# Mixture of experts on one core: the routing products of the later 52 tiles move from ahead of the expert loop to behind its first seven units

## The diff under test

The 52 routing products are issued inside the expert loop, eight behind each of the units 0 to 6 (four behind the last). Their results go to the second bank of `po`, which the output sum of chunk 1 uses from unit 14 on, and no longer to `p3`. VectorE's routing steps begin at unit 8, from unit 11 on two behind each unit, and ScalarE's exponential for them moves behind the silu of unit 9.

```diff
     TURN_AT = 2 * NG + 8
+    PER_UNIT = 8
+    REST_OUT = 8
...
-            return (po[0:MT, 0, 0:E * FIRST], p3[0:MT, 2, 0:E * REST])[part].rearrange("p (t e) -> p t e", e=E)
+            return (po[0:MT, 0, 0:E * FIRST], po[0:MT, 1, 0:E * REST])[part].rearrange("p (t e) -> p t e", e=E)
...
                 turn_weights(0).then_inc(S["wt_turned"], 1)
-                pe.wait_ge(S["lo_loaded"], 32)
-                for T in range(FIRST, NT):
-                    route(T)
                 pe.wait_ge(S["w_out"], 6)
...
                         pe.wait_ge(S["hid_ready"], n - 2)
-                    if n == 2:
-                        pe.wait_ge(S["exp_in"], 2)
...
-                    if g == 0 and i < 4:
-                        pe.wait_ge(S["wt_out"], 1 if i < 3 else 2)
+                    if g == 0 and i == 1:
+                        pe.wait_ge(S["exp_in"], 2)
+                    if g == 0 and i == 3:
+                        pe.wait_ge(S["wt_out"], 2)
...
                         down((n - 2) // NG, (n - 2) % NG)
+                    if n == 0:
+                        pe.wait_ge(S["lo_loaded"], 32)
+                        pe.wait_ge(S["wt_out"], 1)
+                    for T in range(FIRST + PER_UNIT * n, min(FIRST + PER_UNIT * (n + 1), NT)):
+                        route(T)
...
-                act.wait_ge(S["exp_in"], 2)
-                nc.scalar.activation(P[:, FIRST:NT, :], Q[:, FIRST:NT, :], ACT.Exp).then_inc(S["exp_out"], 1)
                 for n in range(NG * NCHUNK):
...
                     nc.scalar.activation(sg[:, n % 3, :], p1[:, n % 3, 0:MC], ACT.Silu).then_inc(S["silu_done"], 1)
+                    if n == REST_OUT + 1:
+                        act.wait_ge(S["exp_in"], 2)
+                        nc.scalar.activation(P[:, FIRST:NT, :], Q[:, FIRST:NT, :], ACT.Exp).then_inc(S["exp_out"], 1)
...
-                for step in range(2):
-                    route(1, step)
-
...
-                    if n + 2 < ROUTE:
-                        route(1, n + 2)
+                    if n == REST_OUT:
+                        route(1, 0)
+                        route(1, 1)
+                    if 2 <= 2 * (n - REST_OUT - 2) + 2 < ROUTE:
+                        route(1, 2 * (n - REST_OUT - 2) + 2)
+                        route(1, 2 * (n - REST_OUT - 2) + 3)
```

## The program it belongs to

```python
probs = jax.nn.softmax(flat @ router_w.T, axis=-1)
tp, ti = jax.lax.top_k(probs, TOPK)
tp = tp / (jnp.sum(tp, axis=-1, keepdims=True) + 1e-09)
weights = jnp.sum(tp[..., None] * jax.nn.one_hot(ti, NE, dtype=flat.dtype), axis=1)
out = jnp.zeros_like(flat)
for e in range(NE):
    hh = jax.nn.silu(flat @ w1[e].T) * (flat @ w3[e].T)
    out = out + weights[:, e:e + 1] * (hh @ w2[e].T)
return x + out.reshape(Bx, Tx, Cx)
```

## The kernel as it stood

| | |
|---|---|
| time, median of 3 | 3732.97 us |
| profiled execution, its own time | 3731.01 us |
| its span | 3729.1 us |
| mean granted TensorE clock | 0.917 |
| TensorE matmul busy | 3012.1 us (81%) |
| VectorE busy | 2567.4 us (69%) |
| ScalarE busy | 2124.1 us (57%) |
| GpSimd busy | 691.5 us (19%) |

### Profiler output for the unedited kernel

How to read it: one execution, slowest core, us unless ns; L and a number is a source line. 1 busy time by engine, 2 the same in 40 slices (tenths; PEclk the granted TensorE clock), 3 DMA queues, 4 the chain that set the end, 5 groups by cost and what they waited for, 6 DMA issues and landing times. The chain is left out here.

```text
span 3729.1 us, 52319 instructions
## 1 busy us (share of the span) xinstructions
PE 3012.1 (81%) x18466; PEld 1452.6 (39%) x18467; DVE 2567.4 (69%) x4557; ACT 2124.1 (57%) x4320; POOL 691.5 (19%) x728
## 2 busy tenths in 40 slices
PE   4549999999999999965888888879996887671585
PEld 4324433433343344423333333343323754460453
DVE  3629999899999999976878777544442443393596
ACT  2129999899989889964556566623332230220343
POOL 0320121111111111113000000044441001105553
PEclk9979999999999999987899999969997899875898
DMA  2051111111211111103000000063324132370112
GB/s 51 1 128 26 23 23 33 35 23 23 48 41 24 23 32 26 23 14 100 8 8 12 11 8 9 7 142 76 74 64 114 42 70 52 92 167 19 34 32 63
DMA packets 125433, 167.88 MB, mean 45 GB/s; under 512 B 88024, under 2 KB 99929, under 8 KB 117361
## 3 DMA queue, kind: packets, MB, share of 16 engines
q1 hardware_dynamic: 109408, 152.88, 18.3%
q10 hardware_dynamic: 10545, 6.23, 0.6%
q0 software_dynamic: 5248, 5.71, 0.6%
HBM read 86.55 MB, written 40.19 MB: 34 GB/s over the span
## 5 line engine op out<-in xcount | busy, mean ns | idle before, releaser
L1131 DVE TENSOR_REDUCE att_NM<-att_ring 128x1 f32<-128x1024 f32 x1024 | 1181.8, 1213 | 101.9 <-PE att_ring L922 98.8
L999 ACT ACTIVATE att_ring<-att_ring,att_NM 128x1024 f32<-128x1024 f32 x1024 | 1113.9, 1088 | 115.3 <-DVE att_NM L1131 113.9
L920 PE MATMUL att_ring<-att_q,att_k 64*128 64x512 f32 x2048 | 1057.2, 626 | 66.8 <-ACT att_ring L999 35.5
L922 PE MATMUL att_ring<-att_q,att_k 64*128 64x512 f32 x2048 | 1057.2, 626 | 0.0
L920 PEld LDWEIGHTS att_ring<-att_q,att_k 64*128 64x128 f32 x2048 | 331.7, 187 | 686.3 <-ACT att_ring L999 479.3
L1677 DVE TENSOR_REDUCE gqa_NM<-gqa_ring 128x1 f32<-128x512 f32 (+3 forms) x640 | 350.5, 603 | 109.1 <-PE gqa_ring L1475 57.7
L1614 ACT ACTIVATE gqa_PT<-gqa_ring 128x512 f32<-128x512 f32 (+3 forms) x640 | 313.8, 542 | 159.3 <-PE gqa_ring L1498 95.4
L922 PEld LDWEIGHTS att_ring<-att_q,att_k 64*128 64x128 f32 x2048 | 331.8, 187 | 0.0
L1475 PE MATMUL gqa_ring<-gqa_KS,gqa_QS 128*128 128x512 bf16 (+3 forms) x640 | 221.9, 378 | 50.1 <-ACT gqa_PT L1614 17.6
L2105 DVE TENSOR_TENSOR moe_hh<-moe_sg,moe_p 128x484 f32<-128x484 f32 x204 | 134.2, 658 | 165.8 <-ACT moe_sg L2013 162.9
L1498 PE MATMUL gqa_ring<-gqa_QS,gqa_KS 128*128 128x512 bf16 (+3 forms) x640 | 223.9, 363 | 29.2 <-ACT gqa_PT L1614 20.4
(11 more groups left out here) (527 smaller groups left out, 4573.5 us busy)
## 6 DMA issues: line engine op xcount, KB each, us to landing
moe_xw<-route_weights SPq DMA_DIRECT2D x17, 968.0 KB, 7.1
att_k<-att_k SPq DMA_DIRECT2D x32, 512.2 KB, 7.0
att_q<-att_q SPq DMA_DIRECT2D x32, 512.2 KB, 8.3
n_T<-h SPq DMA_DIRECT2D x40, 192.0 KB, 4.2
by_freq<-stu_Yf SPq DMA_DIRECT2D x16, 320.0 KB
stu_YT<-by_freq SPq DMA_DIRECT2D x16, 320.0 KB, 5.0
sel_X<-in_x SPq DMA_DIRECT2D x4, 1024.0 KB
sorted_x<-tree_Z ACTq DMA_DIRECT2D x8, 462.0 KB, 4.0
```

Source lines behind the costliest of these rows:

```text
L920: nc.tensor.matmul(to[0:TT, 0:512], lo[0:64, par, TT * t:TT * t + TT], mlo[0:64, par, CK * ck:CK * ck + 512], start=True, stop=True)
L922: nc.tensor.matmul(to[0:TT, 512:1024], hi[64:128, par, TT * t:TT * t + TT], mhi[64:128, par, CK * ck + 512:CK * ck + 1024], start=True, st ...
L999: nc.scalar.activation(to[0:TT, :], to[0:TT, :], ACT.Exp, bias=NM[0:TT, turn % 2, g, ck:ck + 1], accum_out=SS[0:TT, turn % 2, g, ck:ck + 1 ...
L1131: nc.vector.tensor_reduce(NM[0:TT, turn % 2, g, ck:ck + 1], slot("score", turn, n)[0:TT, :], AX.X, ALU.max, negate=True).then_inc(S["max_r ...
```

## Forecast, written ahead of the run

TensorE was taken as the bound. Unit 7 starts 4.8 us later, the 6.3 us earlier loop start included; one more half-clock unit adds 2.6, VectorE and table loads 1 to 2: +9 us, 3742 us, range 3735 to 3756.

## Measured

Run time went up by 0.7%.

| | before | after |
|---|---|---|
| time, median | 3732.32 us (6 runs) | 3758.22 us (6 runs) |
| ratio | | 1.007, 95% interval 1.006 to 1.0081 |
| profiled execution, its own time | 3731.01 us | 3757.17 us |
| its span | 3729.1 us | 3755.4 us |
| mean granted TensorE clock | 0.917 | 0.916 |

The account below looks back on a forecast made before the run.

Parts of the forecast that it names:

- The wait ahead of the loop hides 12 of the 18 us of products: Ahead of the loop: 12 of 18 us of routing hidden by GpSimd's first tile, about 6.3 us exposed, which the change buys.
- The products' own price: Inside the loop: a pass 0.19 us at half clock, about 0.10 at full; eight products 3.0 us at half clock.
- The clock rises a little late: Loop start: unit 7 4.8 us later if the clock rose as early; one unit more at half clock adds about 2.6.
- the right danger: Before the change, routing products alone let the clock fall to 0.50, where it stayed; so no rise as early was expected.
- a full-clock rhythm of about 3.2 us: After unit 1, at full clock: 44 products at 0.2 us (9.1 us) and five units (7.7 us).
- The +20 us case: Loop start: the whole mixed stretch of units and products stays at half clock, +20 us; no chance of its own given.
- VectorE's double steps and ScalarE's two table loads: In the loop: two 0.58 us steps beside 0.66 in a 1.54 us unit, two 1.28 us loads; 1 to 2 us.
- the feared 2.44 us steps: VectorE's routing steps in the loop: normally 0.58 us, but single ones took 2.44 us; part of the 1 to 2 us.

## Review

### Why the prediction was wrong: the clock stayed down as long as products stood between the units

The main cause of the loss: narrow routing products (8 columns behind 121 columns of weights) between the units of the expert loop held TensorE at 1.2 GHz for the whole mixed stretch, where before only the first three units ran so. Seven units and 52 products took 39.3 us at a granted clock of 0.50; seven units alone had taken 13.1. With the products put back ahead of the loop and all else kept, the kernel took 3737.1 us instead of 3758.2.

- *The wait ahead of the loop hides 12 of the 18 us of products, so an earlier start buys 6.3 us.* Right: unit 0 started 6.0 us earlier, counted from the weights' transposes.
- *The products' own price, about 0.2 us at full clock and 0.37 at half.* Nearly right: 0.21 us at full clock in the kernel that was made to enter the loop at it, 0.40 at half.
- *The clock rises a little late: one unit more at half clock than if it rose as early as before, so 4.8 + 2.6 us.* This is the step that failed. The forecast named the right danger (in the kernel before, the products alone had let the clock fall to 0.50, where it stayed), and then counted one unit more at half clock, where all seven, unit 7 behind them and the beginning of unit 8 ran so. It held a full-clock rhythm of about 3.2 us for a unit with its products; the trace has up to 6.6 us, 5.6 on average. The price that it set on one such unit, 2.6 us, was right (18.6 us over seven units is 2.7); the count was wrong. An estimate of the clock's share: seven units at full clock take 2 x 1.0 + 5 x 1.56 = 9.8 us and 52 products 10.9, together 20.7, so 18.6 of the 39.3 us are the clock. The kernel before lost 3.3 us to it in the same units (13.1 less 9.8). So of the +26.2 us, 15.3 are the clock and 10.9 the products' own work, most of which the wait ahead of the loop had hidden. Without the clock's part the sum would be -6.0 + 10.9 + 2.8 for the late steps, about 8 us.
- *The +20 us case, named as the outcome if the whole mixed stretch stays at half clock.* That is the case that came, somewhat dearer (stage +24.7): the clock also stayed low through unit 7 and into unit 8 (1.7 us), and the late steps took more than allowed. It should have been the middle of the forecast, not its far end: the range ended at 3756.
- *VectorE's double steps and ScalarE's two table loads cost 1 to 2 us.* Right in mechanism, short in size: they cost 2.8 us. Units 8 to 21 took 2.8 us more than before with the products ahead of the loop and only these steps late, and TensorE's waits for VectorE's product make 2.0 of them. The steps fell behind GpSimd's early tiles, and none took more than 0.59 us, so the feared 2.44 us steps did not come in this kernel (with the steps four units later, one of 2.33 us did); it is two steps of 0.6 us beside 0.66 us in each unit that is too much for 1.56.

The Trainium skill, page "TensorE: Matmul & The Clock Gate", section "What's actually happening", says that the array's clock has two states, 1.2 and 2.4 GHz, and that the hardware sets it by how busy the engine has been recently. The traces here agree on the two levels (0.50 and 1.00 in every stretch that lies clear of a change), but "busy" there is not the busy time of a profile: the mixed stretch had 35.37 of 35.37 us of it at 0.50.

What the runs showed for it: with one product of 416 columns in place of the 52 narrow ones, the clock rose in the loop and the kernel took 3735.5 us. Filling the wait with matmuls of 484 columns so that the loop began at 1.00 saved little (3756.1 us), because the clock fell after two units and sixteen products. Four products per unit over thirteen units, instead of eight over seven, made it worse (3769.9 us, of which 3.9 us came from a stretched vector step and not from the products), and all 52 in one piece behind the seventh unit made it better (3749.8 us). A loss that were only the products' work made visible would have been the same in the last three. What stays open is how few products per unit the full clock bears, as only none (one wide product of 416 columns), four and eight were tried. It is open too what in the narrow products does it: the wide product had the same 121 columns of weights and the same bank, but it changed both the columns per product and the number of weight loads.

### What to carry to other kernels

Work that TensorE does with few columns per load of weights is cheapest in one piece, in a wait that exists anyway, even if that wait ends some us late; spread between the units of a dense loop it can bring every one of them to half clock. Before moving such work, look at the granted clock of the stretch where it stands now: at 0.50 with TensorE 100% busy, its new neighbours may run so too, as they did here. And steps spread over another engine may take no more per unit than the bound engine leaves: 0.66 + 2 x 0.6 us did not fit into 1.56.

### What the runs showed of the hardware

- A granted clock of 1.00 did not outlast a pause of 3.0 us: with the last wide matmul ended at 2481.72, the stretch from 2481.70 to 2483.00 has a mean of 0.83 and the next one 0.50, so it fell about 0.9 us later (0.66 of 1.3 us at full). With the pause filled, it stood at 1.00 into the loop. A pause of 2.35 us in the loop, with four products per unit, was followed by 3.4 us at 0.50 too; eight waits of at most 0.5 us in the loop of the changed kernel left it at 1.00.
- It comes back later than the cause ends: the piece of 52 products ended at 2517.15, and the stretch from 2520 to 2522 still has 0.52; the next has 1.00.
- VectorE's steps on 121x416 elements took 0.58 us, but before the change single ones took 2.44 us; in that stretch (2500 to 2520 us) GpSimd was busy for 13.35 of 20 us. After the change they ran with GpSimd at 0.00, and none was stretched. In two experiments the late steps met a busy GpSimd again, and single ones took 1.74 and 2.33 us. The Trainium skill, page "SBUF — State Buffer", section "SBUF: two separate sides", has VectorE and GpSimd share one pair of ports under a lock that is held for a whole instruction; the rows agree with it, though no run here isolates it.
- A change of ScalarE's table cost 1.31 us from the end of the silu to the start of the exponential (2532.14 to 2533.46), and the same again on the way back: 3.18 us until the next silu, which shows as a wait of 2.97 us on VectorE.
